# Folding the mixer's weights in the first pass, and reordering the loads at two stage starts

## The edit

- Norm pass: it loads the eleven inputs of the fold (about 2.1 MB) while blocks 0 to 3 are in work, folds them on TensorE and VectorE in single steps at blocks 56 to 64, and stores the four results (about 0.9 MB) to a new DRAM tensor `fold_scratch` at its end, waiting for them.
- Norm pass, attention bias: `wb` is now four matrices of 16 columns, of which only the 4 columns of one image row are not zero. The four products of a block add up in the same 16 partitions of PSUM, where each had its own group of 32 partitions; one store per block takes the place of four.
- Attention pass: VectorE splits the four weights Wq, Wk, Wv, Wg, and TensorE starts, once those four have landed. The other five loads are issued after the first two `zT` loads and awaited later; three constants of the recurrence are loaded at row 1.
- Mixer pass: the loads of block 0 are issued first, then three tiles for the normalisation, then six for the products. VectorE splits `rw` and `ew` after its first round of the loop, and the products wait for that split.

```diff
 norm_pass, sync:
+                if isinstance(m, int) and 0 <= m < 4:
+                    for dst, src in mixer_w[3 * m:3 * m + 3]:
+                        sp.dma_start(dst, src).then_inc(f_in, 16)
...
                 if inside(m - 2, N0):
                     upto(sp, b_s, m - 1)
-                    for r in range(QR):
-                        sp.dma_start(b_v[m - 2, r], bias[u % 2][DH * r:DH * r + HEADS, :]
-                                     ).then_inc(b_out[u % 2], 16)
+                    sp.dma_start(b_v[m - 2], bias[u % 2][:]).then_inc(b_out[u % 2], 16)
...
             pipeline(sp, body, FIRST, LAST, LOOP0, LOOP1, U)
+            sp.wait_ge(fold_v, 6)
+            for (a, z), tile in zip(FOLD_AT, (ew[:], mix[:].rearrange("p t g -> p (t g)"),
+                                              out_b[:].rearrange("p h c -> p (h c)"), rw[:])):
+                sp.dma_start(fold_d[:, a:z], tile).then_inc(parked, 16)
+            sp.wait_ge(parked, 16 * 4)
 norm_pass, scalar:
-                    act.activation(bias[b][:], psB[b][:, 0:COLS], ACT.Identity, scale=-1.0).then_inc(b_s, 1)
+                    act.activation(bias[b][:], psB[b][0:QR * HEADS, 0:COLS], ACT.Identity, scale=-1.0).then_inc(b_s, 1)
 norm_pass, tensor:
                     for r in range(QR):
-                        last = pe.matmul(psB[a][DH * r:DH * (r + 1), 0:COLS], wb[:],
-                                         zt[a][:, r * COLS:(r + 1) * COLS], start=True, stop=True)
+                        last = pe.matmul(psB[a][0:QR * HEADS, 0:COLS], wb[:, r, :],
+                                         zt[a][:, r * COLS:(r + 1) * COLS], start=r == 0, stop=r == QR - 1)
                     last.then_inc(b_mm, 1)
+                if isinstance(m, int):
+                    fold_step(m)
+            def fold_step(m):          # vector has the evictions at m = 56, 58, 60, 62, 64
+                if m == 57:
+                    pe.wait_ge(f_in, 16 * 11)
+                    pe.wait_ge(fold_v, 1)
+                    for h in range(2):
+                        last = pe.matmul(psF[:, h, :], mean[:], ew[:, h * 512:(h + 1) * 512], start=True, stop=True)
+                    last.then_inc(fold, 1)
+                elif m == 59:
...
 attention_pass, sync:
             loads = [(w_s[:, i, :], io[n]) for i, n in enumerate(("Wq", "Wk", "Wv", "Wg"))]
-            loads += [(wo_s[:], io["Wo"]), (wt_s[:], io["WT"]), (ident[:], io["ident"])]
-            loads += [(bias[:, t], bias_d[t * P:(t + 1) * P]) for t in range(NT)]
             for dst, src in loads:
                 sp.dma_start(dst, src).then_inc(w_in, 16)
-
-            for dst, src in ((consts[0][:], io["VT"]), (consts[1][:], io["ident"]), (consts[2][:], io["bn_cols"])):
-                sp.dma_start(dst, src).then_inc(c_in, 16)
+            later = [(wo_s[:], io["Wo"]), (wt_s[:], io["WT"]), (ident[:], io["ident"])]
+            later += [(bias[:, t], bias_d[t * P:(t + 1) * P]) for t in range(NT)]
...
+                if isinstance(k, int) and k == FIRST:
+                    for dst, src in later:
+                        sp.dma_start(dst, src).then_inc(rest_in, 16)
 attention_pass, vector:
-            dve.wait_ge(w_in, 9 * 16)
+            dve.wait_ge(w_in, 4 * 16)
             dve.tensor_copy(w_h[:], w_s[:]).then_inc(w_split, 1)
             dve.wait_ge(w_split, 1)
             dve.tensor_tensor(w_l[:], w_s[:], w_h[:].bitcast(F32), ALU.subtract).then_inc(w_split, 1)
+            dve.wait_ge(rest_in, 5 * 16)
 attention_pass, tensor:
-            pe.wait_ge(w_in, 9 * 16)
-            pe.wait_ge(w_split, 5)
+            pe.wait_ge(w_split, 2)
 
             def body(k, u):
+                if isinstance(k, int) and k == 0:
+                    pe.wait_ge(rest_in, 5 * 16)
+                    pe.wait_ge(w_split, 5)
 mixer_pass, sync:
-            for dst, src in loads:
-                sp.dma_start(dst, src).then_inc(w_in, 16)
+            norm_w = [(out_b[:].rearrange("p h c -> p (h c)"), out_b_d), (ln_w[:], io["ln_w"]), (ln_b[:], io["ln_b"])]
+            product_w = [(mix[:].rearrange("p t g -> p (t g)"), mix_d), (wet[:], io["WeT"]), (ident[:], io["ident"]),
+                         (rw[:], rw_d), (dec[:], io["dec"]), (ew[:], ew_d)]
...
             for m in range(FIRST - 1, LAST + 1):
                 body(m, m % U)
+                if m == FIRST - 1:
+                    for dst, src in norm_w:
+                        sp.dma_start(dst, src).then_inc(ln_in, 16)
+                    for dst, src in product_w:
+                        sp.dma_start(dst, src).then_inc(w_in, 16)
 mixer_pass, vector: (the 25 lines of the fold go out; the split stays, after the first round)
-            dve.wait_ge(w_in, 15 * 16)
...
+            def split_weights():
+
+                dve.wait_ge(w_in, 6 * 16)
+                dve.tensor_copy(rwhl[:, 0, :], rw[:])
+                dve.tensor_copy(ewh[:], ew[:]).then_inc(split_s, 1)
+                dve.wait_ge(split_s, 1)
+                dve.tensor_tensor(rwhl[:, 1, :], rw[:], rwhl[:, 0, :].bitcast(F32), ALU.subtract)
+                dve.tensor_tensor(ewl[:], ew[:], ewh[:].bitcast(F32), ALU.subtract).then_inc(split_s, 1)
 mixer_pass, tensor:
-            pe.wait_ge(w_in, 15 * 16)
-            pe.wait_ge(fold_v, 1)
...
+            pe.wait_ge(w_in, 6 * 16)
+            pe.wait_ge(split_s, 2)
```

More of the change, by code:

```diff
@@ L95, with norm_pass @@
 QT = QR * NT
-def norm_pass(nc, io, zt_d, bias_d):
+HALVES = 2
+WID = 4
+TILES = HALVES * WID
+NM = ROWS // WID
+ROUTE, GAP = 17, 9
+SUMS = 3
+FX = 16
+FOLD_AT = ((0, EXPERTS * P), (EXPERTS * P, EXPERTS * P + 2 * COLS), (EXPERTS * P + 2 * COLS, EXPERTS * P + 3 * COLS),
+           (EXPERTS * P + 3 * COLS, EXPERTS * P + 3 * COLS + EXPERTS))
+def norm_pass(nc, io, zt_d, bias_d, fold_d):
     ctx = ExitStack()
@@ L110, in norm_pass @@
         ident = sb("ident0", [P, P])
-        wb = sb("wb", [P, DH])
+        mean, wet, be = sb("mean_f", [P, P]), sb("wet_f", [P, P]), sb("be_f", [P, P])
+        w1, w2, w3t, w32, mix = (sb(n, [P, 2, COLS]) for n in ("w1", "w2", "w3t", "w32", "mix_f"))
+        b12, b12w = sb("b12", [P, 4]), sb("b12w", [P, 4, P])
+        b3, mix_b = sb("b3", [P, COLS]), sb("mix_b", [P, COLS])
+        out_b = sb("out_b_f", [P, HALVES, P])
+        rw, rb = sb("rw_f", [P, EXPERTS]), sb("rb", [P, EXPERTS])
+        ew, eb = sb("ew_f", [P, EXPERTS * P]), sb("eb", [P, EXPERTS * P])
+        wb = sb("wb", [P, QR, QR * HEADS])
         ln_cols = sb("ln_cols", [P, 2])
@@ L121, in norm_pass @@
         zt = [sb(f"zt0_{u}", [P, QR * COLS]) for u in range(2)]
-        bias = [sb(f"bias0_{u}", [P, COLS]) for u in range(2)]
+        bias = [sb(f"bias0_{u}", [QR * HEADS, COLS]) for u in range(2)]
         psT = [ctx.enter_context(nc.psum_tensor(f"psT0_{i}", [P, 2, 512], F32)) for i in range(2)]
         psB = [ctx.enter_context(nc.psum_tensor(f"psB0_{i}", [P, 512], F32)) for i in range(2)]
+        psF = ctx.enter_context(nc.psum_tensor("psF0", [P, 2, 512], F32))
         w_in, setup, passed_pool, passed_dve = sem("w_in0"), sem("setup0"), sem("passed_pool0"), sem("passed_dve0")
@@ L130, in norm_pass @@
                                    "b_mm", "b_s"))
+        f_in, fold, fold_v, parked = sem("f_in"), sem("fold"), sem("fold_v"), sem("parked")
         zt_out = [sem(f"zt_out0_{u}") for u in range(2)]
@@ L134, in norm_pass @@
         zt_v = zt_d.rearrange("p (m t) -> m p t", t=QR * COLS)
-        b_v = bias_d.rearrange("(m r) h k -> m r h k", r=QR)
+        b_v = bias_d.rearrange("(m r) h k -> m (r h) k", r=QR)
         N0 = ROWS // QR
@@ L152, in _ @@
                 sp.dma_start(x_t[u][:], x_v[u]).then_inc(x_in[u], 16)
+            mixer_w = [(w1[:], io["W1"].rearrange("(t p) g -> p t g", t=2)),
+                       (w2[:], io["W2e"].rearrange("(t p) g -> p t g", t=2)),
+                       (w3t[:], io["W3eT"].rearrange("(t p) g -> p t g", t=2)),
+                       (b12[:], io["b12"]), (b3[:], io["b3"]), (wet[:], io["WeT"]), (be[:], io["be"]), (rw[:], io["rw"]),
+                       (rb[:], io["rb"]), (ew[:], io["ew"]), (eb[:], io["eb"])]
             def body(m, u):
+                if isinstance(m, int) and 0 <= m < 4:
+                    for dst, src in mixer_w[3 * m:3 * m + 3]:
+                        sp.dma_start(dst, src).then_inc(f_in, 16)
                 if inside(m - 1, N0):
@@ L169, in _ @@
             pipeline(sp, body, FIRST, LAST, LOOP0, LOOP1, U)
+            sp.wait_ge(fold_v, 6)
[3 more added lines that the diff above has]
+            sp.wait_ge(parked, 16 * 4)
             for u in range(2):
                 sp.wait_ge(zt_out[u], 16 * N0 // 2)
-                sp.wait_ge(b_out[u], 16 * QR * N0 // 2)
+                sp.wait_ge(b_out[u], 16 * N0 // 2)
         @block.gpsimd
@@ L224, in body @@
                     last.then_inc(xd_s, 1)
+                if isinstance(m, int):
+                    fold_step(m)
+            def fold_step(m):
+                if m == 56:
+                    dve.wait_ge(f_in, 16 * 11)
```

(121 more changed lines are left out.)

## The computation

```python
z  = ln(x) * ln_scale + ln_bias                       # norm pass
bias = z @ Wb                                         # 4 heads, one value per token and head
s  = q k^T / sqrt(32) + bias[:, None];  a = softmax(s)
x  = x + (sigmoid(z @ Wg) * (a @ v)) @ Wo             # attention pass, z with Wq, Wk, Wv, Wg
x  = x + recurrence(batchnorm(ln(x) @ W.T), V)        # recurrence pass
u  = gelu(ln(x) * ln_w + ln_b)                        # mixer pass, from here on
u  = grid_mlp(u, W1, b1); u = grid_mlp(u, W2, b2); u = grid_mlp(u, W3, b3)
x  = x + u @ We.T + be
p  = softmax(ln(x) @ router_w + router_b); best two experts, renormalised
x  = x + sum over the two of p * (ln(x) @ expert_w[e] + expert_b[e])
```

## Where the time went without the edit

| what | value |
|---|---|
| median of 3 runs | 3783.07 us (3781.57 to 3785.5) |
| the profiled execution, its own time | 3784.09 us |
| its span in the trace | 3782.5 us |
| mean granted TensorE clock | 0.951 of full speed |
| PE busy | 3495.8 us (92%) |
| DVE busy | 3426.9 us (91%) |
| ACT busy | 3223.0 us (85%) |
| POOL busy | 3030.3 us (80%) |
| first load of the attention pass is issued | 258.91 us |
| first load of the mixer pass is issued | 2390.20 us |
| loads of x, 512 KB each, from issue to landing | 4.4 us |

### One profiled run, no edit

One profiled execution on the slowest core, in us unless ns is written; L12 is line 12 of the kernel. 1 busy time (PEld: TensorE's weight loads), 2 busy tenths in 40 slices (PEclk: granted clock), 3 DMA queues, 4 the chain that ended last, 5 costly groups with the idle time before them and its releaser, 6 DMA issues. The chain is left out here.

```text
span 3782.5 us, 110613 instructions
## 1 busy us (share of the span) xinstructions
PE 3495.8 (92%) x29084; PEld 2822.9 (75%) x29084; DVE 3426.9 (91%) x14326; ACT 3223.0 (85%) x10376; POOL 3030.3 (80%) x3979
## 2 busy tenths in 40 slices
PE   5659999999999999999998798399999999999997
PEld 3338888888888888888886576288888888888886
DVE  8869999999999999999997897399999999999997
ACT  7869999999999999999997665288888888888886
POOL 6648888888888888888887200289999999999996
PEclk8769999999999999999999898699999999999999
DMA  8862222222222222222224599311111111112111
GB/s 255 275 222 63 78 73 71 80 71 71 80 71 73 78 71 75 76 73 76 73 75 148 202 402 418 133 34 50 56 54 48 55 52 53 54 49 56 54 43 31
DMA packets 383862, 385.06 MB, mean 102 GB/s; under 512 B 22432, under 2 KB 321440, under 8 KB 379296
## 3 DMA queue, kind: packets, MB, share of 16 engines
q1 hardware_dynamic: 383648, 382.65, 32.2%
HBM read 213.75 MB, written 168.82 MB: 101 GB/s over the span
## 5 line engine op out<-in xcount | busy, mean ns | idle before, releaser
L597 ACT ACTIVATE prob<-score,least 128x256 f32<-128x256 f32 x2048 | 1018.2, 505 | 0.1
L509 DVE CUSTOM_DVE_ANT_0 score<-psS,bias 128x256 f32<-128x256 f32 x2048 | 744.3, 420 | 52.0 <-PE psS L737 47.2
L1444 ACT ACTIVATE scaled<-psE,gate 128x128 f32<-128x128 f32 x2048 | 573.0, 375 | 119.6 <-PE psE L77 118.8
L664 PE MATMUL psT<-ident,prob 128*128 128x128 f32 x4096 | 575.7, 273 | 0.0
L505 DVE COPY probT<-psT 128x512 f32<-128x512 f32 x768 | 518.0, 675 | 2.8 <-PE psT L664 2.7
L75 PE MATMUL psE<-ewh,xh_m 128*128 128x512 f32 x1024 | 454.3, 444 | 35.3 <-DVE acc L1343 28.3
L664 PEld LDWEIGHTS psT<-ident,prob 128*128 128x128 f32 x4096 | 460.7, 141 | 6.0 <-issue 0.5
L1343 DVE SCALAR_TENSOR_TENSOR acc<-psE,gate,acc 128x128 f32<-128x128 f32 x1536 | 418.0, 341 | 0.0
L76 PE MATMUL psE<-ewl,xh_m 128*128 128x512 f32 x1024 | 415.9, 406 | 0.0
L77 PE MATMUL psE<-ewh,xl_m 128*128 128x512 f32 x1024 | 414.7, 405 | 0.0
L1222 POOL TENSOR_TENSOR t2e<-t,out_b 128x512 f32<-128x512 f32 x128 | 161.3, 1284 | 301.8 <-DVE out_b L1276 293.2
(11 more groups left out here) (202 smaller groups left out, 10904.8 us busy)
## 6 DMA issues: line engine op xcount, KB each, us to landing
x<-in_x SPq DMA_DIRECT2D x64, 512.0 KB, 4.4
zt_scratch<-zt SPq DMA_DIRECT2D x64, 512.0 KB, 4.9
zT<-zt_scratch SPq DMA_DIRECT2D x256, 128.0 KB, 2.5
x_t<-in_x SPq DMA_DIRECT2D x256, 128.0 KB, 2.3
t_scratch<-t SPq DMA_DIRECT2D x256, 128.0 KB, 1.8
wx_scratch<-wx SPq DMA_DIRECT2D x64, 512.0 KB, 3.5
t1b<-t_scratch SPq DMA_DIRECT2D x64, 512.0 KB, 10.0
wxb<-wx_scratch SPq DMA_DIRECT2D x32, 1024.0 KB, 14.3
```

Of the source, the lines that this page charges most:

```text
L509: last = dve.tensor_tensor_reduce(out=score[a][:, t, n, :], in0=psS[n][:, t * COLS:(t + 1) * COLS], in1=bias[:, t, n, :], scale=1.0, scala ...
L597: last = act.activation(prob[v][:, t, n, :], score[v][:, t, n, :], ACT.Exp, bias=least[v][:, t, n:n + 1], scale=-1.0, accum_out=total[v][: ...
L664: last = pe.transpose(psT[n % 2][:, j * COLS + t * P:j * COLS + (t + 1) * P], prob[b][:, t, n, j * P:(j + 1) * P], ident[:])
L1444: last = act.activation(scaled[t // WID][:, t % WID, e, :], psE[i][:, 1, e * P:(e + 1) * P], ACT.Identity, scale=gate[u % 2][:, t, 4 + e:5 ...
```

## Forecast, written ahead of the run

The prediction took the kernel, where changed, as bound by latency at two stage starts and by a nearly full norm pass. Its terms, 23 + 5 - 4 - 4 - 1 + 4 - 5, gave 18 us gained: 3765 us, range 3750 to 3779.

## Measured

The edit saved 1.0% of the run time.

The changed kernel takes 3744.44 us (median of 5 runs, 3742.41 to 3746.61) where the kernel before takes 3784.0 us (median of 5, 3781.57 to 3785.5). The ratio is 0.9896, 95% interval 0.9883 to 0.991: 39.6 us gained, outside the range on its fast side.

What follows compares the result with a forecast made beforehand.

Steps and rivals of the forecast that it cites:

- The mixer's start: Mixer pass: with block 0 loaded first, first statistics at about 2395 us in place of 2418.1 us; 23 us gained.
- Attention's start: Start of the attention pass: with four weights alone, TensorE starts near 264.5 us in place of 269.8 us; 5 us gained.
- The added loads, fold and stores of the results: Norm pass: 2.1 MB more loads lose 4 us, the fold in eight blocks 4 us, the final stores 1 us.
- One bias store in place of four frees SyncE's queue: 4 us gained.: Norm pass, attention bias: one store per block in place of four frees SyncE's queue; 4 us gained.
- I charge 5 us for slow blocks: Norm pass: in-line bias products, about 1.9 us a block, fit at full clock, but granted clock is 0.67; 5 us lost.
- the rival in which they make TensorE the limit: Norm pass: in-line products at 1.2 GHz limit TensorE, 0.5 us or more per block; 3792 us; chance of slower 0.05.
- the forecast's sum of 18 us: Whole kernel: 23 + 5 - 4 - 4 - 1 + 4 - 5 = 18 us gained, 3765 us.

## Afterwards

### Why the prediction missed on the fast side

**The main cause of the result is two things of about equal size: the mixer no longer folds before its first block (22.8 us from the mixer's first load to the end of the span in the two profiles, 20.4 us by the mean of five kernels with the same mixer), and SyncE issues one bias store per block in the norm pass where it issued four (25.1 us: with the four stores put back alone the kernel took 3769.6 us against 3744.4 us).** The first was forecast at its size; the second was forecast at 4 us and is why the time lies outside the range. Attention's earlier start adds 5.0 to 6.4 us; the added work in the norm pass takes 5.9 to 8 us, and about 2 us go between the start of the recurrence and the mixer's first load, for a reason that no run isolates.

- *The mixer's start, forecast 23 us gained.* Right. From the mixer's first load to its first statistics it is 6.7 us, before 27.9 us. Of the 21.2 us that this saves, 20.4 us arrive at ScalarE's first work on the block. Two small things were not in the forecast. The first statistics wait for a third constant (`ln_b`), so they come 6.7 us after the first load and not 4.8 us. And the weight split hides on VectorE, which still waits 3.3 us for ScalarE after it, but a short GpSimd instruction beside it took 0.93 us where it took 0.20 us before, and ScalarE waits for that one. With the constants loaded first, the split ahead of the statistics and the fold still out, 3747.9 us, the loss is 3.5 us: the fold and the six loads were the larger part.
- *Attention's start, forecast 5 us gained.* Right. TensorE starts 5.8 us after the pass's first load, before 10.9 us. The stage as a whole gained 6.4 us in the profile of the changed kernel and 3.7 to 5.9 us in the five others that share its code, 5.0 us on average.
- *The added loads, fold and stores of the results, forecast 4 + 4 + 1 = 9 us lost.* Right in kind, and near in size. With the whole bias path put back, attention's first load stands at 264.8 us against 258.9 us before: 5.9 us, and about 8 us as estimated from the medians. No run parts the three terms.
- *"One bias store in place of four frees SyncE's queue: 4 us gained."* **This is the step that failed.** The mechanism was named and its size was wrong: 25.1 us by the run with four stores put back, and with the whole bias path put back 23.7 us by the medians and 20.5 us at attention's first load. The forecast gives no working for the 4 us. It read the DMA share of 85% and the busy shares of VectorE and ScalarE (68 and 67 of 80 us) as a pass that is nearly full, and SyncE as a side matter. SyncE's own rows were the ones to add up: in the kernel before, one block holds an x load (0.42 us), a `zt` store (0.36 to 0.38 us) and four bias stores (1.9 to 2.5 us), with gaps of 0.19 to 0.61 us between them that SyncE's own short instructions fill, which is the whole block of 3.5 to 4.4 us. Its list of waits between 60 and 200 us is empty. After, it waits 63 of 140 us. The rest of the pass hung on it: ScalarE lost 18.9 us in that stretch to the `zt` store and VectorE 13.4 us to the x load, and after the change 2.6 us and next to nothing. That it is the number of the stores is shown: with four in place of one, packets (80808) and bytes (71.38 MB) up to attention's first load are the same. That it works through SyncE's time is read from these rows; a run with the four stores on another engine's queue would settle it and is missing.
- *The order of the queue.* With four stores and the x load issued ahead of them the kernel took 3770.8 us, no better than 3769.6 us; the lateness moved from the `zt` store to the bias stores (19.8 us of ScalarE's waits). So the place of the x load is not the cause. SyncE itself waited 10.5 of 140 us in that kernel, so its issue time alone does not account for all of it there.
- *"I charge 5 us for slow blocks", for the products in line; and the rival in which they make TensorE the limit.* Wrong. The products do take longer (1.90 us a block where they took 0.64 us at full clock and 1.08 us at the low one). But with them the granted clock in the norm pass is 1.00 where it was 0.67, so the transposes take 0.28 us each on average where they took 0.35 us, and TensorE, 70 of 80 us busy, keeps up. With four stores the form of the products made no difference that can be told (3769.6 us in line, 3768.1 us side by side). With one store and products side by side the kernel took 3753.6 us, 9.2 us more than the changed kernel, and 4.8 us more at attention's first load; waits of that experiment's own are in this, and how much the lower clock (0.75 to 0.84) adds stays open. That the longer products raise the clock is shown by the two kernels with four stores: in line, TensorE busy 61.5 of 80 us, the granted clock is 1.00; side by side, 47.9 of 80 us, it is 0.79. This agrees with the Trainium skill, page "TensorE: Matmul & The Clock Gate", section "What's actually happening": the throttled state is the default, and activity releases it.
- The sum with measured terms, from the two profiled executions: 22.8 (mixer) + 6.4 (attention) - 5.9 (added work) + 20.5 (bias path) - 2.0 (recurrence and the step behind it) = 41.8 us, against 41.9 us between the spans and 39.6 us between the medians. With 20.5 us in place of the forecast's 4 less 5, the forecast's sum of 18 us would have been 39.5 us, with the other terms as they were. That this meets 39.6 us so closely is in part luck: the other terms are off by a few us that cancel.

With four stores the DMA engines' share stood at 85 to 92% between 60 and 200 us, and in the changed kernel at 96%, so they were not full before. By SyncE's rows what the four stores cost is the time of the engine that issues them, 0.5 to 0.6 us each with the short instructions between them. The Trainium skill, page "DMA: Bandwidth & Descriptors", section "Measured (HBM→SBUF, 128 partitions, SWDGE, issued from GpSimd)", says to batch DMAs and calls transfers under 64 KB "descriptor-dominated"; its measurements are of loads issued from GpSimd. This case has stores issued from SyncE. It agrees that four of 4 KB were worth merging into one (25.1 us), but not as to why: packets and bytes stayed the same.

### What to carry to other kernels

Treat the engine that issues DMAs as an engine with a budget: add up its issue times over one period, taken from the steady middle of the pass and not from its quiet end, and look whether it ever waits. If its list of waits is empty and the others wait for its DMAs, suspect the count of its DMAs before bytes, order and the busy shares of the others: here three stores fewer per block were worth 25.1 us, with the same bytes. A start that loads and folds before the first block pays in full, and moving that work into an earlier pass cost less than it saved (5.9 to 8 us here, against 16.7 us from the mixer's first load to its first statistics). And when a stage is compared between single profiles, look at what the same code takes in the other runs: it spread over 2.8 us in attention and 4.6 us in the mixer.

### What the runs showed of the hardware

- Four stores of 4 KB took 1.9 to 2.5 us of SyncE's queue in the full norm pass, against 1.6 us in its last blocks. Between 60 and 200 us one took 0.27 us to issue by the median and up to 0.99 us; a single 16 KB store from 16 partitions took 0.33 us each time.
- With four stores, a granted clock of 1.00 in place of 0.69 to 0.79 brought nothing: 3769.6 us at the higher clock and 3768.1 us at the lower.
- Beside VectorE's subtraction of a 128x1024 tile, a GpSimd instruction on a 128x8 tile took 0.93 us; without it, in the kernel before and in the one with the split ahead of the statistics, 0.20 us.
- From 18 to 38 us after attention's first load the granted clock was 0.70 in the kernel before and 0.80 to 0.95 in the six kernels with the new start of attention. The 0.95, and the shortest attention stage, are of the changed kernel's profile alone; an edit of the mixer only, with the same norm and attention passes, had 0.80. How much of attention's gain is the clock's, no run isolates.
